# A scan layer: every fourth diagonal on GpSimd, two copies per batch moved to VectorE, softplus finished by groups of two batches

## What was changed

Three things change, all in `layer_scan`.

1. Every fourth diagonal (d % 4 == 3, 16 of 64) is made by POOL in one instruction, ident times a broadcast column of `bT`: the first before the scan, when all of `dtx` is there, the others after the second pair of every odd block. ACT makes the other 48. PE waits on one of two semaphores.
2. In the loop over batches DVE makes `rows_b` and the middle part of `bc`. ACT keeps `bc`, `mid`, |x| and exp, with `mid` behind the first half's exp.
3. ln, sum and product run by group of two batches and half, 1024 columns each (four pieces instead of two); PE turns a half as soon as its own piece is there, and the products that nothing reads are 14 instead of 22.

```diff
@@ gpsimd
+            def build(d):
+                g, bb, _, n = unit(d // 2 * 2 * C + d % 2)
+                if d >= DIAGS:
+                    pool.wait_ge(pushed, (d // 2 - 1) * 2 * C)
+                b = g * G2 + bb
+                column = bT[:, b * TPB:(b + 1) * TPB, n].unsqueeze(2).to_broadcast([P, TPB, P])
+                pool.tensor_tensor(diag[:, d % DIAGS, :, :], bcast(k.ident[:, 0:1], (0, TPB), (1, P)), column, ALU.mult).then_inc(diag_by_pool, 1)
+
+            pool.wait_ge(bT_ready, 1)
+            pool.wait_ge(dtx_ready, 2 * C)
+            build(3)
...
+                d = 2 * (blk + 2) + 1
+                if p % C == C - 1 and d % 4 == 3 and d < UNITS // C:
+                    build(d)
@@ scalar
-                act.activation(rows_b[:, b, :], k.bank[4 + b][0:2 * N, :], ACT.Copy).then_inc(rows_ready, 1)
                 act.activation(bc[:, b, :], k.bank[4 + b][0:6 * N, :], ACT.Copy).then_inc(bc_high, 1)
-                act.wait_ge(rest_ready, b + 1)
-                act.activation(bc[2 * N:4 * N, b, :], rest[2 * N:4 * N, b % 2, :], ACT.Copy)
-                act.activation(mid[4 * N:6 * N, b % 2, :], rest[4 * N:6 * N, b % 2, :], ACT.Copy).then_inc(mid_ready, 1)
...
+                    if c == 0:
+                        act.wait_ge(rest_ready, b + 1)
+                        act.activation(mid[4 * N:6 * N, b % 2, :], rest[4 * N:6 * N, b % 2, :], ACT.Copy).then_inc(mid_ready, 1)
             act.wait_ge(dt_ready, C * B)
-            for c in range(C):
-                act.activation(dtx[:, c, :, :], dtx[:, c, :, :], ACT.Ln, bias=1.0).then_inc(soft_ready, 1)
+            for g in range(B // G2):
+                for c in range(C):
+                    own = dtx[:, c, g * G2:(g + 1) * G2, :]
+                    act.activation(own, own, ACT.Ln, bias=1.0).then_inc(soft_ready, 1)
...
             for d in range(DIAGS):
-                build(d)
+                if d % 4 != 3:
+                    build(d)
@@ vector
                 dve.tensor_tensor(rest[:, b % 2, :], k.bank[4 + b][0:6 * N, :], bc[:, b, :], ALU.subtract).then_inc(rest_ready, 1)
+                dve.tensor_copy(rows_b[:, b, :], k.bank[4 + b][0:2 * N, :]).then_inc(rows_ready, 1)
+                dve.wait_ge(rest_ready, b + 1)
+                dve.tensor_copy(bc[2 * N:4 * N, b, :], rest[2 * N:4 * N, b % 2, :]).then_inc(part_ready, 1)
...
-            for c in range(C):
-                dve.wait_ge(soft_ready, c + 1)
-                link(dve.tensor_tensor(dt_[:, c, :, :], dt_[:, c, :, :], dtx[:, c, :, :], ALU.add))
-                dve.tensor_tensor(dtx[:, c, :, :], dt_[:, c, :, :], xc[:, c, :, :], ALU.mult).then_inc(dtx_ready, 1)
+            for i in range(B // G2 * C):
+                g, c = i // C, i % C
+                bs = slice(g * G2, (g + 1) * G2)
+                dve.wait_ge(soft_ready, i + 1)
+                link(dve.tensor_tensor(dt_[:, c, bs, :], dt_[:, c, bs, :], dtx[:, c, bs, :], ALU.add))
+                dve.tensor_tensor(dtx[:, c, bs, :], dt_[:, c, bs, :], xc[:, c, bs, :], ALU.mult).then_inc(dtx_ready, 1)
@@ tensor
-            k.idle_products(pe, 22, 7)
-            pe.wait_ge(dtx_ready, C)
+            k.idle_products(pe, 14, 7)
             pe.wait_ge(bT_ready, 1)
             for b in range(B):
                 for c in range(C):
+                    pe.wait_ge(dtx_ready, b // G2 * C + c + 1)
...
-                pe.wait_ge(diag_ready, d + 1)
+                if d % 4 == 3:
+                    pe.wait_ge(diag_by_pool, d // 4 + 1)
+                else:
+                    pe.wait_ge(diag_by_act, d // 4 * 3 + d % 4 + 1)
```

More of the change, by code:

```diff
@@ L1196, in layer_scan @@
         dtx_ready, skip_ready = sem("dtx_ready"), sem("skip_ready")
-        bT_done, bT_ready, dtx_turned, diag_ready, pushed = sem("bT_done"), sem("bT_ready"), sem("dtx_turned"), sem("diag_ready"), sem("pushed")
+        bT_done, bT_ready, dtx_turned, pushed = sem("bT_done"), sem("bT_ready"), sem("dtx_turned"), sem("pushed")
+        diag_by_act, diag_by_pool = sem("diag_by_act"), sem("diag_by_pool")
         dtxT_ready = [sem("dtxT_by_act"), sem("dtxT_by_dve")]
@@ L1200, in layer_scan @@
         spread_ready, shift_ready, bc_high, paired = sem("spread_ready"), sem("shift_ready"), sem("bc_high"), sem("paired")
-        rows_ready, rest_ready, mid_ready = sem("rows_ready"), sem("rest_ready"), sem("mid_ready")
+        rows_ready, rest_ready, mid_ready, part_ready = sem("rows_ready"), sem("rest_ready"), sem("mid_ready"), sem("part_ready")
         scanned, weighed, pool_weighed, summed, gated = sem("scanned"), sem("weighed"), sem("pool_weighed"), sem("summed"), sem("gated")
@@ L1308, in build @@
                     last = act.activation(diag[:, d % DIAGS, j, :], k.ident[:], ACT.Copy, scale=bT[:, b * TPB + j, n:n + 1])
-                last.then_inc(diag_ready, 1)
+                last.then_inc(diag_by_act, 1)
             for c in range(C):
@@ L1329, in _ @@
                 d = q // (2 * C) * 2 + 2 + (q % (2 * C) - 1)
-                if q >= 2 * C and q % (2 * C) in (1, 2) and d < UNITS // C:
+                if q >= 2 * C and q % (2 * C) in (1, 2) and d < UNITS // C and d % 4 != 3:
                     build(d)
@@ L1372, in _ @@
                 dve.wait_ge(mid_ready, b + 1)
+                dve.wait_ge(part_ready, b + 1)
                 dve.tensor_tensor(bc[4 * N:6 * N, b, :], rest[4 * N:6 * N, b % 2, :], mid[4 * N:6 * N, b % 2, :], ALU.subtract).then_inc(bc_ready, 1)
             dve.wait_ge(gated, C * B)
-            for c in range(C):
-                dve.wait_ge(soft_ready, c + 1)
-                link(dve.tensor_tensor(dt_[:, c, :, :], dt_[:, c, :, :], dtx[:, c, :, :], ALU.add))
-                dve.tensor_tensor(dtx[:, c, :, :], dt_[:, c, :, :], xc[:, c, :, :], ALU.mult).then_inc(dtx_ready, 1)
+            for i in range(B // G2 * C):
[4 more added lines that the diff above has]
+                dve.tensor_tensor(dtx[:, c, bs, :], dt_[:, c, bs, :], xc[:, c, bs, :], ALU.mult).then_inc(dtx_ready, 1)
             for b in range(B):
```

## What the kernel has to compute

```python
xz = xn @ w_in
x_b, z = jnp.split(xz, 2, axis=-1)
x_b = _silu(conv(x_b) + conv_b)                 # causal, 4 taps
x_dbl = x_b @ w_xproj
B_mat, C_mat = jnp.split(x_dbl, 2, axis=-1)     # 16 columns each
dt = jax.nn.softplus(x_b @ w_dt + b_dt)

def step(h, ins):
    dt_t, B_t, C_t, x_t = ins
    A_bar = jnp.exp(dt_t[:, :, None] * A[None])
    B_bar = dt_t[:, :, None] * B_t[:, None, :]
    h = A_bar * h + B_bar * x_t[:, :, None]
    y_t = jnp.einsum('bdn,bn->bd', h, C_t)
    return (h, y_t)
y = y + D * x_b
return (y * _silu(z)) @ w_out + residual
```

## Where the time went without the edit

| | us |
|---|---|
| median of three runs | 1696.62 |
| the profiled execution | 1697.44 |
| its span, first to last instruction | 1695.7 |
| busy in the span: PE / DVE / ACT / POOL | 1386.6 / 1173.5 / 795.0 / 717.4 |
| mean granted TensorE clock, share of full | 0.915 |

### One profiled run, no edit

One profiled execution on the slowest core, in us unless ns is written; L12 is line 12 of the kernel. 1 busy time (PEld: TensorE's weight loads), 2 busy tenths in 40 slices (PEclk: granted clock), 3 DMA queues, 4 the chain that ended last, 5 costly groups with the idle time before them and its releaser, 6 DMA issues. The chain is left out here.

```text
span 1695.7 us, 26855 instructions
## 1 busy us (share of the span) xinstructions
PE 1386.6 (82%) x9096; PEld 942.8 (56%) x9096; DVE 1173.5 (69%) x2854; ACT 795.0 (47%) x1482; POOL 717.4 (42%) x905
## 2 busy tenths in 40 slices
PE   4799999947996549988699898989996477389997
PEld 3333333235884327873377676767883277266886
DVE  5777777466555774557589798778777754769776
ACT  2277767631113122217787675445554311164554
POOL 3833341025642028620078687046663051006665
PEclk9699999968998759998899999899997599699999
DMA  1244240000100100100011110554440000074453
GB/s 41 62 115 130 85 142 11 1 26 13 37 25 12 25 0 26 37 20 12 22 38 44 32 44 26 196 125 124 134 125 7 1 1 1 13 225 120 134 131 106
DMA packets 77882, 104.76 MB, mean 62 GB/s; under 512 B 25184, under 2 KB 43120, under 8 KB 77232
## 3 DMA queue, kind: packets, MB, share of 16 engines
q1 hardware_dynamic: 77760, 103.23, 21.3%
HBM read 92.81 MB, written 10.39 MB: 61 GB/s over the span
## 5 line engine op out<-in xcount | busy, mean ns | idle before, releaser
L526 DVE CUSTOM_DVE_ANT_1 la_neg<-bank,la_table 128x512 f32<-128x512 f32 x256 | 166.4, 688 | 44.8 <-PE bank L617 44.2
L1673 POOL TENSOR_TENSOR lh_h_low<-lh_hidden,lh_h_high 128x512 fp32r<-128x512 f32 x84 | 111.4, 1328 | 158.3 <-ACT lh_h_high L1706 157.2
L1389 DVE TENSOR_TENSOR_SCAN le_h<-le_keep,bank 128x512 f32<-128x512 f32 x128 | 152.4, 1212 | 27.0 <-issue 15.5
L1471 PEld LDWEIGHTS bank<-le_diag,le_dtxT 128*128 128x128 f32 x1024 | 126.4, 192 | 58.2 <-ACT le_diag L1308 32.8
L1673 POOL TENSOR_TENSOR lf_h_low<-lf_hidden,lf_h_high 128x512 fp32r<-128x512 f32 x84 | 111.2, 1326 | 108.5 <-ACT lf_h_high L1706 108.3
L1471 PE MATMUL bank<-le_diag,le_dtxT 128*128 128x128 f32 x1024 | 133.4, 279 | 21.2 <-ACT le_diag L1308 12.0
L453 ACT ACTIVATE la_probT<-bank 128x512 f32<-128x512 f32 x256 | 135.6, 605 | 12.9 <-PE bank L636 10.9
L1243 POOL TENSOR_TENSOR le_hc<-le_h,le_c_row 128x512 f32<-128x512 f32 x64 | 81.5, 1274 | 127.9 <-DVE le_h L1389 88.9
L1696 ACT ACTIVATE bank<-bank 128x512 f32<-128x512 f32 x144 | 83.7, 582 | 63.4 <-PE bank L1861 61.7
L1308 ACT ACTIVATE le_diag<-ident,le_bT 128x128 f32<-128x128 f32 x256 | 81.0, 388 | 44.7 <-PE bank L1471 44.7
L48 PE MATMUL bank<-ident 128*128 128x512 bf16 x150 | 43.9, 459 | 62.3 <-DVEq L830 40.4
(11 more groups left out here) (569 smaller groups left out, 3558.5 us busy)
## 6 DMA issues: line engine op xcount, KB each, us to landing
lf_weight<-lf_scratch SPq DMA_DIRECT2D x128, 128.0 KB, 3.0
lh_weight<-lh_scratch SPq DMA_DIRECT2D x128, 128.0 KB, 3.1
le_c_row<-le_scratch SPq DMA_DIRECT2D x32, 256.0 KB, 3.0
la_table<-la_scratch SPq DMA_DIRECT2D x4, 1792.0 KB, 7.1
lf_weight<-lf_scratch SPq DMA_DIRECT2D x64, 64.0 KB, 2.2
lh_weight<-lh_scratch SPq DMA_DIRECT2D x64, 64.0 KB, 2.2
la_bias_parts<-la_scratch_parts SPq DMA_DIRECT2D x12, 248.0 KB, 6.3
lb_w1s<-in_L_ffn_w_dram SPq DMA_DIRECT2D x8, 256.0 KB, 2.8
```

Source lines behind the costliest of these rows:

```text
L526: dve.tensor_tensor_reduce(out=neg[:, u % 2, :].rearrange("p (c i) -> p c i", i=P), in0=k.bank[u % RING1][:].rearrange("p (c i) -> p c i", ...
L1389: dve.tensor_tensor_scan(h[:, i, :], keep[:, i, :], k.bank[4 + q % 2][:], 0.0, ALU.mult, ALU.add).then_inc(scanned, 1)
L1471: last = pe.matmul(k.bank[4 + q % 2][:, j * P:(j + 1) * P], dtxT[:, (g * G2 + bb) * TPB + j, c, :], diag[:, d % DIAGS, j, :], start=True, ...
L1673: pool.tensor_tensor(h_low[:, u % RING, :], hidden[:, u % RING, :], h_high[:, u % RING, :].bitcast(F32), ALU.subtract)\
```

## Forecast, written ahead of the run

ACT and DVE in turn bound the loop, PE and DVE the scan; 1697.4 - 11.6 + 0.4 = 1686.2 against the profiled execution, 1685 on the median's scale; own range 1681 to 1689, 1679 to 1692 with Rivals 1 and 2.

## Measured

The kernel now needs 0.74% less time.

| | before | after |
|---|---|---|
| median of 16 runs, us | 1698.71 | 1685.51 |
| the profiled execution's span, us | 1695.7 | 1681.5 |
| loop over batches, ACT's first row to the last exponential | 25.95 | 18.09 |
| last exponential to the first push | 18.89 | 14.79 |
| first push to the end of the last scan | 213.32 | 210.20 |

The ratio of after to before is 0.9926 with a 95% interval of 0.9907 to 0.9944: 12.6 us less, 9.5 to 15.8. The spans differ by 14.2 us.

A forecast was written before the change was run, and what follows sets the result against it.

The forecast's parts named there:

- the sum: Whole kernel: profiled execution 1697.4, less 11.6 gained, plus 0.4 for the clock, gives 1686.2 us.
- The loop: Loop over batches: first round 5.1 us, then three more; last exponential at 815.0 instead of 822.97, gain 8.0 us.
- ring: Loop over batches: DVE and ACT steps from one round's second exponential to the next's, 4.3 us a round.
- The end of softplus: After the loop: ln, DVE's pieces, turns, copy; first push between 829.7 and 830.8, gain 11.0 to 12.2 including the loop.
- Diagonals: Scan: moving 16 builds from ACT to POOL, 1.27 us each, gains nothing and costs 0; no diagonal on the path.
- Rival 1: Scan: PE's waits named `diag` truly are for diagonals, half of 23 go; 6 us more gained, 1679; 6%.
- PE's filler and the clock: Before the scan: fewer unread products cost nothing themselves; half clock on the scan's first block set at 0.4 us.
- The bound of 1.6: Scan's first block: most that a 3.3 us stretch at half clock could cost, 1.6 us; range 0 to 1.6.
- Rival 2: Turns, first scan block and between groups: half clock eats part; with both against it gain 6.7, 1690; 15%.
- Rival 3: Scan: POOL becomes the bound; 6.5 us lost at 2.42 a build, gain gone at 2.75; 5% for 1690-1695, 4% slower.
- 0.08 - 1.75: Scan: POOL falls behind by the build plus 0.08 less 1.75, its idle time less hand-overs, every two blocks.
- Rival 4: Loop: PE's `w_dt` products late, 5.3 us a round; if clock falls, 3 of 8 us go, 1688; counted with Rival 2.

The follow-up runs named there:

- diag_only: The kernel before with only POOL's builds of every fourth diagonal added; ratio to before 1.0007 (0.9984 to 1.0031).
- no_diag: The changed kernel with all diagonals made by ACT again; 1684.63 us, ratio to before 0.9912.
- six_slots: no_diag with six diagonal slots in place of four, each diagonal built two blocks ahead of its pushes; one run, 1683.2 us.
- filler_none: The changed kernel with no unread products on PE in place of 14; 1682.15 us, ratio to before 0.9919.
- build_thrice: The changed kernel with each of POOL's diagonals made three times over; 1700.73 us, ratio to before 1.0010.
- soft_only: The kernel before with only the third part: ln, sum and product in four pieces, 14 unread products; ratio to before 0.9951, 8.3 us.
- filler_22: The changed kernel with 22 unread products on PE in place of 14; 1684.28 us, ratio to before 0.9935.
- loop_only: The kernel before with only the second part: DVE's two copies and ACT's round of six; ratio to before 0.9929, 12.0 us.

## Looking back

### Why the prediction was right

Forecast 1685, measured 1685.51. That these lie half a us apart is luck; the steps below are not. The interval of the difference is 6 us wide. Against the profiled execution the sum said 1686.2, and the profiled execution of the changed kernel took 1683.24: the clock gave back 4.0 us between the groups and in the output that the sum does not have, two blocks 0.7, while the loop began 0.84 us later and the layers behind took 1.6 more. And the median before stood at 1696.62 in three runs, at 1698.71 in sixteen. The steps, one by one:

- *The loop.* Right: ring 4.3 forecast, 4.33 measured; whole stretch 18.0 (797.02 to 815.0) and 18.09. The copies were 0.67 and 0.42, within their bounds, and cost nothing.
- *The end of softplus.* Right: ln 1.05 forecast, 1.04 measured; DVE's pieces 1.2 and 1.22; the eight 9.6 and 9.67. From the last exponential to the first push 14.7 to 15.8 forecast, 14.79 measured, the end with the full clock.
- *Diagonals.* Right in the path and in the sum: nothing, shown by diag_only, no_diag and six_slots. The build was mis-sized: 1.05 us, not 1.27. Multiplying broadcast operands was cheaper than full ones. Rival 1 falls: in six_slots the row stands unchanged with the diagonals ready a block longer.
- *PE's filler and the clock.* The 0.4 us for a half stretch (one at half clock) on the first block did not come: that block is 8.64 us before and 8.65 after. The bound of 1.6 was of the right size: in six_slots such a stretch fell there (granted clock 0.51 from 832.6 to 836.0), the first scan started 0.9 us later behind the first push and the block took 8.92, together 1.2 us. By the rule of the Trainium skill ("TensorE: Matmul & The Clock Gate", section "Part 1: The HAM clock gate"), as I used it, the shorter filler would have made it likelier. No run bears that use out: with 14 products and with none the block is 8.65 us. What I left out is that the turns are work of PE too: in filler_none the clock was back before the last twelve. Rival 2 had the place between the groups right and the price, 2.7 us, close to the 2.4 seen, but it stood among the losses, and in the profiled run it was a gain.
- *Rival 3.* Its mechanism exists (build_thrice), its size was too dear: two blocks grew 1.04 us, where the build of 3.14 us + 0.08 - 1.75 gives 1.5. The gain was gone at those three builds, against 2.75 forecast, but part of that loss was the clock's. The operand is cheap, so it did not come about.
- *Rival 4.* Did not come: in the loop ACT's only wait with a name is for `rest`, 0.61 us in a round.

### What to carry to other kernels

Before work is moved off an engine, find the path that sets the period by code and times; the name printed beside a wait is that of the semaphore that moved last, which need not be the one that was needed. Here 20 us of ACT's work moved for nothing, while one constant that took a sum off PE's way between two pushes took 0.6 us out of every block. And when an edit shifts a stage in time, read the stages one by one: here stretches at half clock came and went between kernels whose edits lay elsewhere, so their microseconds are to be counted apart from the edit's.

### What the hardware showed that was not expected

Between the two groups PE stands 3.50 us in nine of the ten profiles with the old sum order. What the clock did then differed: a stretch at half clock of 6.8 us in before and diag_only (that block 12.46 and 12.43 us long), of 3.4 us in soft_only, no_diag, six_slots, filler_22 and filler_none (11.37 to 11.75), none in after and loop_only (10.06 and 9.70). The tenth, build_thrice, stands only 2.27 us and has 6.8 us at half clock. The idle time is the same in nine, and the one with less has the longest stretch, so it alone does not decide it. What does, and whether one kernel always falls alike, is open: there is one profile of each.

GpSimd's product of two broadcast operands of 128 x 512 took 1.05 us against 1.27 for full ones, in all 16 instances within 0.01.
